# Queries and keys of an attention block in f16 parts under a power-of-two scale

## The chip, the cores and the metric

The kernel runs on one core of a Trainium2 chip. The metric is the time of one execution in microseconds. The kernel before takes 1478.6 us (median of three runs, 1477.98 to 1478.81).

## What is computed

Tokens x (2048 of width 128, held transposed) go through four residual blocks, each on a layernorm of x: a channel attention with GELU, a SwiGLU with int weights over 127, an attention with 16 heads of 64, and the same SwiGLU once more. The change touches the third:

```python
qkv = x @ W_w.T + W_b
Q, K, V = jnp.split(qkv, 3, axis=-1)
q, k, v = map(split_heads, (Q, K, V))          # 16 heads, DH = 64
dots = jnp.einsum('bhik,bhjk->bhij', q, k) * DH ** -0.5
attn = jax.nn.softmax(dots, axis=-1)           # over all 2048 keys
out = jnp.einsum('bhij,bhjk->bhik', attn, v)
return out.transpose(0, 2, 1, 3).reshape(b, n, H * DH) @ out_w.T + out_b
```

## The kernel before

Products that need more than one pass's precision are made of two parts, high and low. Every matmul of the scores has f32r operands, p and v have f16 ones. For a head, `k1`, `k2`, `q1` and `q2` are tiles of 128 rows (two times 64) and 2048 columns; two matmuls, `k1`'(q1) and `k2`'(q2), summed in PSUM, give the scores with their low parts and with a shift per query, which lies in the first row of `q2` against a row of ones in the first row of `k2`. The shift comes from the maxima of the keys' products with one another: 64 matmuls k1 by k2 (L571) and a reduce of each on VectorE (L981), then one transpose (L573) and an addition (L991).

The attention runs in ticks. There are 64 ticks in a pair of heads and 8 pairs, so 512 in all. In tick p, TensorE does up to three side jobs, the scores of 256 keys by 512 queries (L585 and L586, twice each, 512 columns), and the product with v of tick p - 3: 24 f16 matmuls of 64 or 65 columns (L598 to L602). ACT takes two Exps of each tick's scores, one to fp32 (`p32`, L792) and one to f16 (`p_hi`, L796). POOL subtracts them to `p_lo` (L1122), save in places 29 and 30 of a head and every third tick of the last head, which VectorE does (L1015). The side jobs prepare the next head: four projections (`proj`, three f32r matmuls L472 to L474; VectorE writes k and q at L974 and L975), the 64 maxima, spread two or three a tick over places 3 to 28, the shift at place 29, and for each pair four transposes and four output projections in fp32 (`turn`, `out`).

The order on each engine is written out by hand, with semaphores. `scores` of tick p waits for the Exps of tick p - 2 (two score buffers), `times_v` for p_lo of tick p - 3, a side job for the reader of its PSUM bank (three banks). `p32`, `p_hi` and `p_lo` have four buffers. SP's queue holds the loads of weights and the copies between k1, k2, q1 and q2 (`spread`, `spread_lo`, `place_shift`). POOL splits each next head's weights (`split_wkq`, L1108 and L1110) after its p_lo of place 8; for the first two heads VectorE does it (L957, L958).

Before the attention: the first block to about 83 us, `swiglu(0)` (98.7 to 128.6; twelve steps of two 3-matmul products, and a down projection after the steps 4, 7 and 10 and at the end), a layernorm, the first head's projections, then the projection of all v between which the first head's 64 maxima lie. The SwiGLUs borrow the tiles k1, k2, q1 and q2 for their f32r weights and activations. The first tick starts at 207 us, the last head at 1356 us; a layernorm and `swiglu(1)` end the kernel.

Of the kernel before, what the change touches and what calls it, by code (L numbers as in the profile page):

```python
# [36 lines left out]
P = 128  # L37
EPS = 1e-5
BLK = 512
# [18 lines left out]
DOWN_BANK = (0, 1, 0, 3)  # L58
LOW_DVE = (29, 30)
AUX_BANKS = (5, 6, 7)  # L60

# [56 lines left out]
def block_program(nc, a):  # L118
# [8 lines left out]
    with ExitStack() as ctx:  # L127
# [16 lines left out]
        ident, centre, mean, first_row = (consts[:, i, :] for i in range(4))  # L144
        columns = sb("columns", [P, 5 + HD + 8])
        bq, p1b, p2b, out_b, temp = (columns[:, i:i + 1] for i in range(5))
        kv_bias8, v_bias = columns[:, 5:5 + HD], columns[:, 5 + HD:]
        eps = sb("eps", [P, 1])

        k1 = [sb(f"k1_{i}", [P, T], F32R) for i in range(2)]
        k2 = [sb(f"k2_{i}", [P, T], F32R) for i in range(2)]
        q1 = [sb(f"q1_{i}", [P, T], F32R) for i in range(2)]
        q2 = [sb(f"q2_{i}", [P, T], F32R) for i in range(2)]
        v_flat = sb("v_all", [P, H2 * NT * VW], F16)
# [12 lines left out]
        neg_max = sb("neg_max", [P, NT])  # L169
        shift = sb("shift", [NT, P], F32R)  # L170
        rden = sb("rden", [P, 4])
# [34 lines left out]
        ints, w32 = (ff_w.bitcast(t).rearrange("p (j c) -> p j c", c=P) for t in (I32, F32))  # L206
        w_hi, w_lo = (w[:, 0:3 * FH * P].rearrange("p (j c) -> p j c", c=P) for w in (k1[0], q1[0]))

        def h_parts(i):

            r = i % H_RING
            if r == 4:
                return k1[0][:, 3 * BLK:], q1[0][:, 3 * BLK:]
            return k2[0][:, r * BLK:(r + 1) * BLK], q2[0][:, r * BLK:(r + 1) * BLK]


        wv_hi, wv_lo = q2[1][:, 0:2 * BLK], q2[1][:, 2 * BLK:4 * BLK]
        woT = p_lo[:].rearrange("p r n -> p (r n)").bitcast(F32)[:, 0:1024].rearrange("p (j c) -> p j c", c=C)
# [39 lines left out]
        v_in = [sem(f"v_in{i}") for i in range(2)]  # L258
        wo_in = sem("wo_in")
        kq_split = sem("kq_split")  # L260
        k2_in = [sem(f"k2_in{b}") for b in range(NB)]
# [69 lines left out]
        def _(sp):  # L331
# [30 lines left out]
            def spread(i, n):  # L362

                for b in range(NB):
                    cols = slice(b * BLK, (b + 1) * BLK)
                    sp.wait_ge(kq_split, n * NB + b + 1)
                    sp.dma_start(f32(k2[i][DH:P, cols]), f32(k1[i][0:DH, cols])).then_inc(k2_in[b], 16)
                    if b % 2:
                        if b == NB - 1 and (not isinstance(n, int) or n):
                            sp.wait_ge(shift_in, n * 16)  # L370
                        cols = slice((b - 1) * BLK, (b + 1) * BLK)
                        sp.dma_start(f32(q1[i][0:DH, cols]), f32(k1[i][DH:P, cols])).then_inc(q1_in, 16)
                        sp.dma_start(f32(q1[i][DH:P, cols]), f32(k1[i][DH:P, cols])).then_inc(q1_in, 16)
                sp.wait_ge(q1_in, n * 64 + 64)
                sp.dma_start(f32(shift[:]), f32(k1[i][0:1, :]).rearrange("o (t n) -> o t n", t=NT)).then_inc(k_row_in, 16)

            def spread_lo(i, n, max_done):

                for b in range(NB):
                    cols = slice(b * BLK, (b + 1) * BLK)  # L380
                    sp.wait_ge(aux_done, max_done(b))
                    sp.dma_start(f32(k1[i][DH:P, cols]), f32(q2[i][0:DH, cols])).then_inc(k_lo_in, 16)

            def place_shift(i, n):
                sp.wait_ge(shift_ready, n + 1)
                sp.wait_ge(k_lo_in, n * 64 + 64)
                sp.dma_start(f32(q2[i][0:1, :]).rearrange("o (t n) -> o t n", t=NT), f32(shift[:])).then_inc(shift_in, 16)

# [52 lines left out]
        def _(pe):  # L441
# [28 lines left out]
            def product(out, a_hi, a_lo, b_hi, b_lo, start=True, stop=True):  # L470
# [3 lines left out]
                return pe.matmul(out, a_hi, b_lo, start=False, stop=stop)  # L474

            def swiglu(f, k):

                n = NB * FH

                def down(b):  # L480
                    if b == 2:
                        pe.wait_ge(x_new, NB * (f + 1) + 1)
                    for j in range(FH):
                        if b == NB - 1 and j:
                            keep_warm(1, 2)
                        pe.wait_ge(h_lo_done, n * f + FH * b + j + 1)
                        w = 2 * FH + j
                        last = product(ps[:, DOWN_BANK[b], :], w_hi[:, w, :], w_lo[:, w, :], *h_parts(FH * b + j),
                                       start=(j == 0), stop=(j == FH - 1))
                    last.then_inc(down_done, 1)  # L490

                pe.wait_ge(w_lo_ready, f + 1)
                for i in range(n):
# [211 lines left out]
        def _(act):  # L705
# [106 lines left out]
        def _(dve):  # L812
# [15 lines left out]
            def layernorm(k):  # L828
# [6 lines left out]
                for b in range(NB):  # L835
                    dve.wait_ge(spread_std, NB * k + b + 1)
                    nc.vector.tensor_tensor(xnT[:, cols(b)], ps[:, 4 + b, :], xnT[:, cols(b)], ALU.mult
                                            ).then_inc(normed, 1)

            def swiglu(f):  # L840
                n = NB * FH
# [18 lines left out]

# [93 lines left out]
            def split_wkq(i, loaded):  # L954

                dve.wait_ge(w_in[i], loaded)
                link(nc.vector.tensor_copy(wkq_hi[:], wkq[:]))  # L957
                nc.vector.tensor_tensor(wkq_lo[:], wkq[:], f32(wkq_hi[:]), ALU.subtract  # L958
# [7 lines left out]
            def take(job, bank, m, n):  # L966
# [4 lines left out]
                if kind == "proj":  # L971
                    b = job[2]

                    link(nc.vector.tensor_scalar(k1[i][:, cols(b)], src, bkq[i][:], None, ALU.add))  # L974
                    nc.vector.scalar_tensor_tensor(q2[i][:, cols(b)], src, bkq[i][:], f32(k1[i][:, cols(b)]),  # L975
                                                   ALU.add, ALU.subtract).then_inc(aux_used, 1)
                    dve.wait_ge(aux_used, m + 1)
                    dve.sem_inc(kq_split)
                elif kind == "max":
                    t, kb = max_operands(job[2])  # L980
                    ins = nc.vector.tensor_reduce(maxes[:, t, kb:kb + 1], src, AX, ALU.max).then_inc(aux_used, 1)  # L981
                    if job[2] == 4 * NT - 1:
                        dve.wait_ge(aux_used, m + 1)
                        link(nc.vector.tensor_reduce(row_max[:], maxes[:], AX, ALU.max))
                        nc.vector.tensor_scalar(neg_max[:], row_max[:], -1.0, P_SCALE * DH ** 0.5, ALU.mult, ALU.add
                                                ).then_inc(neg_max_ready, 1)
                elif kind == "shift":
                    if not (isinstance(n, int) and n < 0):
                        dve.wait_ge(shift_in, n * 16 + 16)
                    dve.wait_ge(k_row_in, 16 if isinstance(n, int) and n < 0 else n * 16 + 32)  # L990
                    nc.vector.tensor_tensor(shift[:], src[0:NT, 0:P], f32(shift[:]), ALU.add).then_inc(aux_used, 1)  # L991
                    dve.wait_ge(aux_used, m + 1)
# [60 lines left out]
        def _(pool):  # L1053
            def ones_row(i):

                nc.gpsimd.memset(k2[i][0:DH, :].bitcast(F32), 0.0).then_inc(zeros_done, 1)
                pool.wait_ge(zeros_done, 2 - i)
                nc.gpsimd.memset(k2[i][0:1, :].bitcast(F32), 1.0).then_inc(ones_done, 1)

# [10 lines left out]

            w_parts(0)
            for u in range(3):
                kv_u = kv[:, 4 * u:4 * u + 4, :]
# [107 lines left out]
```

## Time and profile before

| what | us |
|---|---|
| median of three runs | 1478.6 |
| the profiled execution, its own time | 1481.73 |
| its span | 1479.8 |
| TensorE, share of the span busy | 96% |
| VectorE | 71% |
| ACT | 74% |
| POOL | 77% |

The span is that of the instructions; the execution's own time has 1.9 us more around it. PE is TensorE's matmuls, PEld its weight loads (they overlap matmuls), DVE VectorE, ACT ScalarE, POOL GpSimd, SP the engine that issues most DMAs. A matmul's duration in a row is longer than the time for which it holds the array, since matmuls are pipelined: the pace is the difference of two starts. The granted clock is a share of 2.4 GHz.

### The profile page before, as it was taken

Reading aid. Unit: us, or ns where it says so; the run is one execution under the profiler, and the core shown is the slowest. Engines: PE = TensorE matmul, PEld = TensorE weight load, DVE = VectorE, ACT = ScalarE, POOL = GpSimd, SP = SyncE. Lnnn points to the kernel's source line nnn. Section 1 sums busy time; section 2 is a strip of 40 time slices with the busy share of each in tenths; the row PEclk is TensorE's granted clock in tenths of the full one; section 3 lists DMA queues with packets and bytes.
Section 4 is the critical chain, followed back from the end, with each engine's and each line's share of the span. In section 5 each row is a group of like instructions: output and inputs, shape, how many; then the busy total and the mean of one; then the engine's idle time right before and its main releaser. Section 6 shows DMA issues by size and latency. Waiting matters only on the chain.

```text
span 1479.8 us, 37795 instructions
## 1 busy us (share of the span) xinstructions
PE 1422.5 (96%) x16346; PEld 1087.5 (73%) x16346; DVE 1049.4 (71%) x1559; ACT 1088.1 (74%) x1196; POOL 1137.7 (77%) x589
## 2 busy tenths in 40 slices
PE   5798889999999999999999999999999999999988
PEld 2544567787777877887787777777777878777746
DVE  5754877777778777777777777777777777775333
ACT  1244578887787878787887788778877887789944
POOL 2324769897888788888988798879887988788655
PEclk8799899999999999999999999999999999999998
DMA  3000220211111020202020202020202020110000
GB/s 96 0 1 2 51 75 18 46 31 34 45 27 50 13 66 11 66 9 66 13 64 13 66 9 68 9 70 9 67 10 61 17 52 22 45 32 25 2 1 29
DMA packets 30805, 51.41 MB, mean 35 GB/s; under 512 B 8112, under 2 KB 14768, under 8 KB 30640
## 3 DMA queue, kind: packets, MB, share of 16 engines
q1 hardware_dynamic: 28272, 47.69, 12.9%
q8 instruction: 128, 2.10, 0.6%
q10 hardware_dynamic: 2368, 1.32, 0.3%
q14 instruction: 37, 0.30, 0.1%
HBM read 5.67 MB, written 1.05 MB: 5 GB/s over the span
## 4 chain that ended last, share of the span: by engine, by line
PE 84%; DVE 8%; POOL 4%; issue 2%; DMA 1%; ACT 0%; SPq 0%; ACTq 0%; POOLq 0%; DVEq 0%
PE ps L571 16%; PE ps L585 16%; PE ps L586 15%; PE ps L598 8%; PE ps L600 8%; PE ps L602 8%; DVE maxes L981 3%; POOL p_lo L1122 3%; PE ps L472 2%; PE ps L474 2%; PE ps L473 2%; PE ps L578 2%; PE ps L448 1%; PE ps L576 1%; PE ps L459 1%
## 5 line engine op out<-in xcount | busy, mean ns | idle before, releaser
L1122 POOL TENSOR_TENSOR p_lo<-p,p_hi 128x1024 f16<-128x1024 f32 x472 | 1009.5, 2145 | 193.0 <-ACT p_hi L796 179.5
L981 DVE TENSOR_REDUCE maxes<-ps 128x1 f32<-128x512 f32 x1024 | 693.2, 691 | 169.0 <-PE ps L571 161.1
L792 ACT ACTIVATE p<-ps 128x1024 f32<-128x1024 f32 x512 | 528.3, 1032 | 223.0 <-PE ps L586 222.6
L796 ACT ACTIVATE p_hi<-ps 128x1024 f16<-128x1024 f32 x512 | 525.8, 1027 | 0.0
L598 PEld LDWEIGHTS ps<-v_head,p_hi 128*128 128x128 f16 x4096 | 373.5, 96 | 128.2 <-issue 112.7
L598 PE MATMUL ps<-v_head,p_hi 128*128 128x65 f16 x4096 | 433.1, 194 | 2.8 <-POOL p_lo L1122 1.9
L600 PE MATMUL ps<-v_head,p_hi 128*128 128x64 f16 x4096 | 430.0, 195 | 0.0
L602 PE MATMUL ps<-v_head,p_lo 128*128 128x65 f16 x4096 | 427.3, 192 | 0.0
L585 PE MATMUL ps<-q,k 128*128 128x512 f32 x1024 | 425.3, 415 | 1.9 <-ACT p L781 1.9
L571 PE MATMUL ps<-k 128*128 128x512 f32 x1024 | 422.5, 416 | 3.4 <-DVE maxes L981 1.0
L586 PE MATMUL ps<-q,k 128*128 128x512 f32 x1024 | 403.6, 394 | 0.0
L600 PEld LDWEIGHTS ps<-v_head,p_hi 128*128 128x128 f16 x4096 | 380.3, 97 | 10.8 <-issue 10.3
L602 PEld LDWEIGHTS ps<-v_head,p_lo 128*128 128x128 f16 x4096 | 381.0, 99 | 0.0
L571 PEld LDWEIGHTS ps<-k 128*128 128x128 f32 x1024 | 192.5, 188 | 47.0 <-DVE maxes L981 11.5
L586 PEld LDWEIGHTS ps<-q,k 128*128 128x128 f32 x1024 | 193.6, 189 | 33.1
L585 PEld LDWEIGHTS ps<-q,k 128*128 128x128 f32 x1024 | 194.0, 189 | 25.3 <-issue 2.3
L974 DVE TENSOR_SCALAR k<-ps,bkq 128x512 fp32r<-128x512 f32 x64 | 47.9, 749 | 58.5 <-PE ps L474 57.9
L1015 DVE TENSOR_TENSOR p_lo<-p,p_hi 128x1024 f16<-128x1024 f32 x40 | 51.8, 1311 | 35.0 <-ACT p_hi L796 35.0
L1084 POOL TENSOR_TENSOR xn_lo<-o_sb,xn_hi 128x512 fp32r<-128x512 f32 x12 | 14.9, 1274 | 65.8 <-ACT xn_hi L730 65.8
L1103 POOL TENSOR_TENSOR v_all<-p,v_all 128x512 f16<-128x512 f32 x32 | 36.8, 1165 | 18.6 <-ACT p L781 18.6
L997 DVE TENSOR_TENSOR xT_sb<-ps,xT_sb 128x512 f32<-128x512 f32 x32 | 22.1, 691 | 39.1 <-PE ps L578 39.1
L975 DVE SCALAR_TENSOR_TENSOR q<-ps,bkq,k 128x512 fp32r<-128x512 f32 x64 | 48.1, 751 | 2.3
(129 smaller groups left out, 936.4 us busy)
## 6 DMA issues: line engine op xcount, KB each, us to landing
q<-k SPq DMA_DIRECT2D x64, 256.0 KB, 3.6
v_head<-v_all SPq DMA_DIRECT2D x16, 516.0 KB, 3.1
k<-k SPq DMA_DIRECT2D x64, 128.0 KB, 2.2
k<-q SPq DMA_DIRECT2D x64, 128.0 KB, 2.2
xT_sb<-in_xT SPq DMA_DIRECT2D x4, 256.0 KB, 7.2
wkq<-in_wkq SPq DMA_DIRECT2D x16, 64.0 KB, 2.2
out_xT<-xT_sb SPq DMA_DIRECT2D x4, 256.0 KB, 2.5
v_all<-in_wgu SPq DMA_DIRECT2D x2, 384.0 KB, 5.7
```

The costliest lines, as they stand in the source:

```text
L571: return pe.matmul(out, k1[i][:, t * P:(t + 1) * P], k2[i][:, cols(kb)], start=True, stop=True)
L585: pe.matmul(out, k1[i][:, k], q1[i][:, cols(qb)], start=True, stop=False)
L586: last = pe.matmul(out, k2[i][:, k], q2[i][:, cols(qb)], start=False, stop=True)
L598: pe.matmul(out, p_hi[:, p % RING, w], v_head[i][:, k, 0:DH + 1], start=(k == 0 and t == 0), stop=False, skip_group_check=True)
L600: pe.matmul(out[:, 0:DH], p_hi[:, p % RING, w], v_head[i][:, k, DH + 1:VW], start=False, stop=False, skip_group_check=True)
L602: last = pe.matmul(out, p_lo[:, p % RING, w], v_head[i][:, k, 0:DH + 1], start=False, stop=(k == NT - 1), skip_group_check=True)
L792: nc.scalar.activation(p32[:, p % RING, :], src, ACT.Exp, scale=DH ** -0.5)
L796: nc.scalar.activation(p_hi[:, p % RING, :], src, ACT.Exp, scale=DH ** -0.5).then_inc(hi_done, 1)
L975: nc.vector.scalar_tensor_tensor(q2[i][:, cols(b)], src, bkq[i][:], f32(k1[i][:, cols(b)]), ALU.add, ALU.subtract).then_inc(aux_used, 1)
L981: ins = nc.vector.tensor_reduce(maxes[:, t, kb:kb + 1], src, AX, ALU.max).then_inc(aux_used, 1)
L1015: nc.vector.tensor_tensor(p_lo[:, p % RING, :], p32[:, p % RING, :], p_hi[:, p % RING, :], ALU.subtract).then_inc(lo_dve, 1)
L1122: nc.gpsimd.tensor_tensor(p_lo[:, p % RING, :], p32[:, p % RING, :], p_hi[:, p % RING, :], ALU.subtract).then_inc(lo_pool, 1)
```

## The change

k1, k2, q1 and q2 become f16 tiles. So that their values fit, the weights and biases of q and k of every head are multiplied by one power of two, `kq_scale`. It is found on the chip during the first SwiGLU: all heads' weights are loaded once more (1 MB, `w_sq`), squared on POOL, summed over the columns' channels by 16 matmuls with a column of ones, joined with the biases on VectorE, and the largest value goes over the partitions by a transpose and back by a matmul with a row of ones, with small VectorE steps between (`find_scale`, in steps 1, 3 and 5 of the SwiGLU on both engines). Its inverse square goes into Exp's scale as a column (`exp_scale`), and into the shift (`shift_c`); the row of ones in k2 becomes 2^15. Each head's weights are scaled before they are split, on VectorE or POOL. In the diff, the first `find_scale` and the waits are TensorE's, the second is VectorE's; `split_wkq(i, loaded)` is VectorE's (heads 0 and 1), `split_wkq(g, p)` POOL's (heads 2 to 15). The SwiGLU's weights and activations, which lay in the f32r tiles, get tiles of their own.

```diff
+        k1, k2, q1, q2 = zip(*([sb(f"{n}_{i}", [P, T], F16) for n in ("k1", "k2", "q1", "q2")] for i in range(2)))
...
-        shift = sb("shift", [NT, P], F32R)
+        shift = sb("shift", [NT, P], F16)
...
+            sp.dma_start(w_sq[:], a["wkq"].rearrange("h c m -> c h m")).then_inc(w_sq_in, 16)
...
+            def find_scale(i):
+
+                if i == 1:
+                    pe.wait_ge(w_squared, 1)
+                    for h in range(H2):
+                        last = pe.matmul(ps[:, 1, h:h + 1], w_sq[:, h, :], ones_col, start=True, stop=True,
+                                         skip_group_check=True)
+                    last.then_inc(w_summed, 1)
+                if i == 3:
+                    pe.wait_ge(top_ready, 1)
+                    pe.matmul(ps[0:1, 1, P:2 * P], top[:], ident, start=True, stop=True, skip_group_check=True
+                              ).then_inc(top_turned, 1)
+                if i == 5:
+                    pe.wait_ge(top_found, 1)
+                    pe.matmul(ps[:, 1, 2 * P:2 * P + 1], first_row[0:1, :], top_row[0:1, :], start=True, stop=True,
+                              skip_group_check=True).then_inc(top_spread, 1)
...
+                    if f == 0 and b == 1:
+                        pe.wait_ge(scale_ready, 1)
...
-                    nc.scalar.activation(p32[:, p % RING, :], src, ACT.Exp, scale=DH ** -0.5)
+                    nc.scalar.activation(p32[:, p % RING, :], src, ACT.Exp, scale=exp_scale[:])
...
-                    nc.scalar.activation(p_hi[:, p % RING, :], src, ACT.Exp, scale=DH ** -0.5).then_inc(hi_done, 1)
+                    nc.scalar.activation(p_hi[:, p % RING, :], src, ACT.Exp, scale=exp_scale[:]).then_inc(hi_done, 1)
...
+            def find_scale(i):
+                if i == 1:
+                    dve.wait_ge(w_summed, 1)
+                    link(nc.vector.scalar_tensor_tensor(norm2[:], kq_bias, 2.0, kq_bias, ALU.mult, ALU.mult))
+                    link(nc.vector.scalar_tensor_tensor(norm2[:], ps[:, 1, 0:H2], 2.0 * C, norm2[:], ALU.mult, ALU.add))
+                    nc.vector.tensor_reduce(top[:], norm2[:], AX, ALU.max).then_inc(top_ready, 1)
...
             def split_wkq(i, loaded):
 
                 dve.wait_ge(w_in[i], loaded)
+                nc.vector.tensor_scalar(bkq[i][:], bkq[i][:], kq_scale[:], None, ALU.mult).then_inc(dve_step, 1)
+                nc.vector.tensor_scalar(wkq[:], wkq[:], kq_scale[:], None, ALU.mult).then_inc(dve_step, 1)
+                step_wait(2)
...
-                nc.gpsimd.memset(k2[i][0:DH, :].bitcast(F32), 0.0).then_inc(zeros_done, 1)
+                nc.gpsimd.memset(k2[i][0:DH, :], 0.0).then_inc(zeros_done, 1)
                 pool.wait_ge(zeros_done, 2 - i)
-                nc.gpsimd.memset(k2[i][0:1, :].bitcast(F32), 1.0).then_inc(ones_done, 1)
+                nc.gpsimd.memset(k2[i][0:1, :], ONES).then_inc(ones_done, 1)
...
             w_parts(0)
+            pool.wait_ge(w_sq_in, 16)
+            nc.gpsimd.tensor_tensor(w_sq[:], w_sq[:], w_sq[:], ALU.mult).then_inc(w_squared, 1)
...
             def split_wkq(g, p):
+                i = p // HEAD
+                nc.gpsimd.tensor_tensor(bkq[i][:], bkq[i][:], kq_scale[:], ALU.mult).then_inc(wkq_scaled, 1)
+                nc.gpsimd.tensor_tensor(wkq[:], wkq[:], kq_scale[:].broadcast_to([P, P]), ALU.mult
+                                        ).then_inc(wkq_scaled, 1)
+                pool.wait_ge(wkq_scaled, g * 4 + i * 2 + 2)
                 nc.gpsimd.tensor_copy(wkq_hi[:], wkq[:]).then_inc(wkq_half, 1)
```

## Rows read from the trace of the kernel before

**Rows 1.** The page's head, TensorE's share (us, share, instructions), and the chain by engine.

```profile
span 1479.8 us, 37795 instructions
PE 1422.5 (96%) x16346; PEld 1087.5 (73%) x16346; DVE 1049.4 (71%) x1559; ACT 1088.1 (74%) x1196; POOL 1137.7 (77%) x589
PE 84%; DVE 8%; POOL 4%; issue 2%; DMA 1%; ACT 0%; SPq 0%; ACTq 0%; POOLq 0%; DVEq 0%
```

**Rows 2.** Busy by stretch: from:to, length, engines with counts, clock, DMA share, GB/s.

```profile
98.70:102.30 3.60, 3.54 (x9) 2.79 (x10) 0.38 (x1) 2.24 (x3) 3.60 (x3) 0.57 0.00 0
102.30:128.60 26.30, 25.31 (x104) 19.19 (x103) 9.71 (x15) 14.40 (x25) 15.48 (x13) 0.99 0.00 1
163.90:202.30 38.40, 34.74 (x124) 21.54 (x123) 38.36 (x65) 24.72 (x47) 27.34 (x25) 1.00 0.07 17
207.00:1355.80 1148.80, 1147.28 (x14691) 914.63 (x14692) 872.12 (x1329) 926.93 (x960) 970.91 (x479) 1.00 0.16 39
1355.80:1415.80 60.00, 59.03 (x893) 46.88 (x889) 21.48 (x24) 58.06 (x64) 44.51 (x21) 1.00 0.01 3
```

**Rows 3.** Timeline of TensorE, one tick: start, duration, engine, line, operation.

```profile
701.39 0.48 PE L585 MATMUL ps<-q,k 128*128 128x512 f32 x1
701.71 0.39 PE L586 MATMUL ps<-q,k 128*128 128x512 f32 x1
...
702.63 0.40 PE L571 MATMUL ps<-k 128*128 128x512 f32 x1
702.87 0.20 PE L598 MATMUL ps<-v_head,p_hi 128*128 128x65 f16 x1
...
703.62 0.48 PE L585 MATMUL ps<-q,k 128*128 128x512 f32 x1
```

**Rows 4.** Weight loads: the clock of a stretch, a timeline row, two groups of lines.

```profile
50.00:53.50 3.50, 3.50 (x19) 3.50 (x17) 3.23 (x3) 1.61 (x3) 2.21 (x2) 0.50 0.02 5
...
50.15 3.41 PE L529 MATMUL ps<-columns,p_lo 128*128 128x1 f32 x16
...
L602 PEld LDWEIGHTS ps<-v_head,p_lo 128*128 128x128 f16 x4096 | 381.0, 99 | 0.0
L571 PEld LDWEIGHTS ps<-k 128*128 128x128 f32 x1024 | 192.5, 188 | 47.0 <-DVE maxes L981 11.5 <-issue 1.7 <-DVE xT_sb L997 1.2
```

**Rows 5.** ACT: group of Squares; timeline without and with a column operand, and Exps.

```profile
L723 ACT ACTIVATE p<-ps 128x512 f32<-128x512 f32 x16 | 9.4, 595 | 26.6 <-PE ps L459 26.6
...
13.42 1.06 ACT L723 ACTIVATE p<-ps 128x512 f32<-128x512 f32 x2
...
42.85 0.69 ACT L761 ACTIVATE v_all<-ps,columns 128x512 f32<-128x512 f32 x1 [4.84 <-PE ps L521]
43.43 0.39 ACT L763 ACTIVATE v_all<-v_all,eps 128x128 f32<-128x128 f32 x1
...
1387.08 1.03 ACT L792 ACTIVATE p<-ps 128x1024 f32<-128x1024 f32 x1
...
1388.88 1.06 ACT L792 ACTIVATE p<-ps 128x1024 f32<-128x1024 f32 x1
```

**Rows 6.** Timeline of POOL around one split of a head's weights.

```profile
692.98 0.29 POOL L1108 CAST wkq_hi<-wkq 128x128 fp32r<-128x128 f32 x1
693.35 0.46 POOL L1110 TENSOR_TENSOR wkq_lo<-wkq,wkq_hi 128x128 fp32r<-128x128 f32 x1
693.77 8.56 POOL L1122 TENSOR_TENSOR p_lo<-p,p_hi 128x1024 f16<-128x1024 f32 x4
```

**Rows 7.** Timeline ahead of the attention: POOL, TensorE's wait, VectorE's first maxima.

```profile
46.15 2.35 POOL L1075 TENSOR_TENSOR v_all<-v_all 128x1024 f32<-128x1024 f32 x1 [23.50 <-DVE v_all L912]
...
150.13 1.79 POOL L1058 MEMSET k<- 1x2048 f32 x1
...
152.03 0.77 PE L472 MATMUL ps<-xn_hi,wkq_hi 128*128 128x512 f32 x1 [10.14 <-POOL k L1058]
...
163.90 16.24 DVE L981 TENSOR_REDUCE maxes<-ps 128x1 f32<-128x512 f32 x27
```

More of the change, by code:

```diff
@@ L59 @@
 LOW_DVE = (29, 30)
+KQ_LIMIT = 2.0 ** 11
+ONES = 2.0 ** 15
 AUX_BANKS = (5, 6, 7)
@@ L144, in block_program @@
         ident, centre, mean, first_row = (consts[:, i, :] for i in range(4))
-        columns = sb("columns", [P, 5 + HD + 8])
+        columns = sb("columns", [P, 5 + HD + 8 + H2])
         bq, p1b, p2b, out_b, temp = (columns[:, i:i + 1] for i in range(5))
-        kv_bias8, v_bias = columns[:, 5:5 + HD], columns[:, 5 + HD:]
+        kv_bias8, v_bias, kq_bias = columns[:, 5:5 + HD], columns[:, 5 + HD:13 + HD], columns[:, 13 + HD:]
         eps = sb("eps", [P, 1])
[L152 to L155, printed above, removed]
+        ones_col = sb("ones_col", [P, 1])[:]
+        with nc.sbuf_tensor("ff_parts", [P, 8 * BLK], F32R) as t, nc.sbuf_tensor("wv_parts", [P, 8 * BLK], F32R) as u:
+            ff_parts, wv_parts = t, u
+        k1, k2, q1, q2 = zip(*([sb(f"{n}_{i}", [P, T], F16) for n in ("k1", "k2", "q1", "q2")] for i in range(2)))
+        w_ff = sb("w_ff", [P, 2, 3 * FH * P], F32R)
+        h_last = sb("h_last", [P, 2, BLK], F32R)
+        w_sq = sb("w_sq", [P, H2, P])
+        top, top_row, kq_scale, exp_scale, shift_c = (
+            sb(n, [P, 1]) for n in ("top", "top_row", "kq_scale", "exp_scale", "shift_c"))
+        norm2 = sb("norm2", [P, H2])
         v_flat = sb("v_all", [P, H2 * NT * VW], F16)
@@ L206, in block_program @@
         ints, w32 = (ff_w.bitcast(t).rearrange("p (j c) -> p j c", c=P) for t in (I32, F32))
-        w_hi, w_lo = (w[:, 0:3 * FH * P].rearrange("p (j c) -> p j c", c=P) for w in (k1[0], q1[0]))
+        w_hi, w_lo = (w_ff[:, i, :].rearrange("p (j c) -> p j c", c=P) for i in range(2))
         def h_parts(i):
@@ L259, in block_program @@
         wo_in = sem("wo_in")
+        w_sq_in, w_squared, w_summed, top_ready, top_turned, top_found, top_spread, scale_ready, wkq_scaled = (
+            sem(n) for n in ("w_sq_in", "w_squared", "w_summed", "top_ready", "top_turned", "top_found", "top_spread",
+                             "scale_ready", "wkq_scaled"))
         kq_split = sem("kq_split")
@@ L386, in place_shift @@
                 sp.wait_ge(k_lo_in, n * 64 + 64)
-                sp.dma_start(f32(q2[i][0:1, :]).rearrange("o (t n) -> o t n", t=NT), f32(shift[:])).then_inc(shift_in, 16)
+                sp.dma_start(q2[i][0:1, :].rearrange("o (t n) -> o t n", t=NT), shift[:]).then_inc(shift_in, 16)
             load_w(0, 0)
@@ L500, in swiglu @@
                         pe.wait_ge(h_done, n * f + i - 2)
+                    if f == 0:
+                        find_scale(i)
                     bank = 2 + 2 * (i % 3)
@@ L854, in swiglu @@
                                             ALU.mult).then_inc(h_done, 1)
+                    if f == 0:
+                        find_scale(i)
                     if j == 2 and b:
@@ L857, in swiglu @@
                 down(NB - 1)
+            nc.vector.memset(ones_col, 1.0)
             nc.vector.memset(eps[:], EPS).then_inc(eps_ready, 1)
@@ L990, in take @@
                     dve.wait_ge(k_row_in, 16 if isinstance(n, int) and n < 0 else n * 16 + 32)
-                    nc.vector.tensor_tensor(shift[:], src[0:NT, 0:P], f32(shift[:]), ALU.add).then_inc(aux_used, 1)
+                    nc.vector.tensor_tensor(shift[:], src[0:NT, 0:P], shift[:], ALU.add).then_inc(aux_used, 1)
                     dve.wait_ge(aux_used, m + 1)
```

41 lines of the change are left out of this document (30 added, 11 removed).

## The prediction

> **What bounds the kernel now.** I read the page first, then busy time by stretch, then the timeline of one tick, because a share of busy time doesn't say which wait ends last. The page puts TensorE at 96% of the span and at 84% of the chain that ended last [rows 1]. The stretches show where the time lies: 480 ticks (heads 0 to 14) fill 207.0 to 1355.8 us, that is 2.393 us a tick, and TensorE is busy for 1147.3 of 1148.8 us, at full clock; ACT has 926.9 and POOL 970.9 there, so both have slack [rows 2]. The last head, 60.0 us, is another matter: no maxima are left to compute, and ACT (58.1) is as full as TensorE (59.0) [rows 2]. 163.9 to 202.3 is VectorE's (38.36 of 38.40): it reduces the first head's 64 maxima [rows 2, 7].
>
> One tick on TensorE shows what a faster operand can win [rows 3]. Six f32r matmuls of 512 columns start at 701.39 to 702.63; from the second on they follow each other by 0.92 / 4 = 0.230 us, but the first holds the array for 0.32. Then 24 f16 matmuls of 64 or 65 columns take 703.62 - 702.87 = 0.75 us, 31 ns each.
>
> **Why the operand's width could matter.** At full clock 65 columns are 27 ns of the 31, so an f16 matmul adds about 4 ns to its columns; 512 columns would be 213 + 4 = 217 ns against 230. The first matmul after an f16 group costs 0.09 more. The trace says what that is: in the group at 50.15, 16 fp32 instructions with one moving column, nothing but weight loads, take 3.41 / 16 = 0.213 us each at a granted clock of 0.50 (the 1.2 GHz level), so 0.107 at 2.4 GHz [rows 4]. Under a 27 ns matmul, 80 ns of such a load stay uncovered, close to the 0.09. An f16 load is covered inside those 31 ns; its row is 99 ns long, the f32r one 188 [rows 4].
>
> **The change part by part.** (a) 512-column matmuls of the 15 heads: 4 x 480 scores and 15 x 64 maxima, 2880 in all. Gain 0.230 - 0.217 = 13.5 ns each: 39 us. No f16 matmul of 512 columns is in the trace; the bounds are 0 and 16 ns (the bare columns), 0 to 46 us. I take 217, since the f16 rows are the nearest of their kind. By the Trainium skill's "TensorE: Matmul & The Clock Gate" (Back-to-back issue gap) a warm 512-column matmul starts every 216 ns; the f32r rows miss that by 14 ns, and with 216 this term would be 3 us larger.
>
> (b) First matmul after each f16 group: 0.32 becomes 0.23 or less, 0.085 of gain over the pitch, x 477: 41 us. Bounds 0 (the 0.09 is a change of group, not a load) and 0.09 (43 us).
>
> (c) Exp takes its scale from a column on the chip instead of a constant. No Exp row shows it, but others do. A Square of 512 columns without a column operand lasts 0.60, and two together 1.06, so the second starts 0.46 after the first. An Identity of the same size with a bias column lasts 0.69, and the next, which has one too, starts 0.58 after it [rows 5]. So 0.09 by the durations and 0.12 by the starts, twice a tick. Back to back ACT now needs 1388.88 - 1387.08 = 1.80 us a tick [rows 5]; with the column 2.0. Bounds 0 and 0.24 a tick; I take 0.2, between the two rows. Where does it show? TensorE's new tick is 0.75 + n x 0.217 with n = 4 + its maxima: 2.05 with two, 2.27 with three, 1.62 with none. Ticks of two or three hide ACT. In each head two or three ticks (places 29 to 31) have no maximum, 0.4 us shorter than ACT; the two score buffers let TensorE be early by some 0.6 once. That leaves 0.4 us in an even head and 0.1 in an odd one (it has an output projection in between): +4 us.
>
> (d) The last head: ACT binds nearly alone. Its 31 ticks up to the last one's start take 31 x 2.0 = 62 against 60.0 now [rows 2], and the last tick's two Exps and the waits around the projections 0.5 more: +2.5 us, where TensorE alone would have saved 4. Bounds: -2 (no column cost) to +5.
>
> (e) Finding the scale, inside the first SwiGLU (98.7 to 128.6), where TensorE runs at 0.57, later 0.99, of the clock and is busy for 28.9 of 29.9 us [rows 2]: whatever enters its queue moves the end. 16 fp32 products with one moving column are 32 instructions: 32 x 0.213 = 6.8 us at the lower clock, 3.4 at the full one [rows 4]. They come after the first two 3-matmul products, in the stretch with clock 0.57, whose rise may then come later: six more 512-column matmuls at double length, 1.2 us. A wait at the fourth product (VectorE's three linked small steps must follow its second multiply) about 1; the later round trip hides behind a down projection; two small matmuls 0.5. Sum +9.5, bounds 4 and 13. The load of 1 MB for it and POOL's squaring (2048 elements, at p_lo's rate about 4.3 us) fall into POOL's 23.5 us of idleness before 46.15 [rows 7]: nothing.
>
> (f) Scaling a head's weights. VectorE's two extra steps before the first maxima, where VectorE binds [rows 2]: +0.4. POOL's split, now 0.79 us of its queue (692.98 to 693.77), gets one 128x128 step like L1110's 0.46, a 128x1 step and a wait, about 0.7 [rows 6]. Queued behind it is the p_lo of the next tick, on which three ticks later a p_hi/p_lo product of TensorE waits. POOL needs 30 x 2.12 + 1.5 = 65 us in a head, TensorE (2.393 - 0.166) x 32 = 71. The delay of 1.4 us after the split is worked off at some 0.06 a tick, and p_lo has time in hand: it is ready 1.3 (scores) + 2.1 (two Exps) + 2.1 = 5.5 us after its tick's start and is needed after three ticks and the scores, 3 x 2.17 + 1.3 = 7.8. I take 0 on the path, bound +1 us a head (15 us).
>
> (g) Small things: less time for the reduce of the last maximum ahead of the shift transpose and for a bank that an output turn shares with a projection, 0.1 us each a head: +2 us. The spreads move half the bytes; TensorE waited for none of them in these heads. POOL's memsets of k2 end a wait of 10.1 us (152.03) and take 1.79 each [rows 7]; at half the bytes that may become 0.9 or stay. I take no change, bound -1.8. VectorE still reads fp32 from PSUM for k and q: nothing.
>
> **Sum.** -39 - 41 + 4 + 2.5 + 9.5 + 0.4 + 2 = -61.6 us. The profiled execution had a span of 1479.8 us and took 1481.7; the median of the runs is 1478.6, 3.1 less. The difference is laid on the median: 1478.6 - 61.6 = 1417 us.
>
> **The rivals.**
> R1, Exp's scale column is free: (c) and (d) fall away, and TensorE's gain in the last head stays, some 9 us less: 1408. For it: Exp might fetch it under its neighbour; against it: the 0.58 beside 0.46 [rows 5]. By the Trainium skill's "ScalarE: Activation LUTs" (What ACT_TABLE_LOAD costs) each pointer operand adds about 93 ns to an ACTIVATE, and neighbours overlap by about as much; that speaks for (c).
> R2, POOL takes the place: its lag after the split doesn't go away before the short ticks 29 to 31, and TensorE waits about 1 us a head: +15, 1432. For it: in these ticks its need (2.10 to 2.14) and TensorE's (2.05 and 2.27 in turn) are nearly the same [rows 3, 6]; against it: 6 us of slack over a head.
> R3, only the uncovered load goes and the 0.230 stays: +39, 1456. For it: 512 f32r columns take 230 [rows 3] even where each load has 213 ns to hide in, which the load's width alone doesn't explain.
> R4, slower: neither (a) nor (b) comes, since 0.230 and 0.09 belong to 512-column streams and to the change of group, not to the load of fp32 weights. All added work stays: +18, 1497. It decides from a gain of 18 / 480 = 38 ns a tick downwards. Against it are the 0.107 us load and the 31 ns pitch.
>
> **How the numbers follow.** The forecast of 1417 (with its own range 1408 to 1426) 0.52, R1 0.12, R2 0.20, R3 0.10, R4 0.05, and 0.01 for a mixture near no change. The range takes in R1 with (a) at its upper end, 1399, and R2 with ACT's upper bound, 1443; R3 and R4 stay outside. Chances (0.2%, some 3 us, is what a measurement can tell from no change): faster 0.94, same 0.01, slower 0.05.
>
> **What would show it.** In the timeline of a tick, 512-column f16 matmuls 217 ns apart and the first after a group no longer 0.32; Exp rows of 1.12 us and 0.98 to 1.01 apart; a last head of 62 us or more; 8 to 11 us between the first and the last product of the first SwiGLU beyond today's. R2 would show as TensorE's idle time put down to POOL p_lo, R3 as 0.230 in the new timeline. The forecast hangs on (a) and (b) most of all: each alone is 40 us, and neither has a row of its own kind before the change.

## The result and the profile after

The changed kernel takes 1453.9 us (median of four runs, 1449.8 to 1455.2) against 1478.7 before (1478.0 to 1483.1): ratio 0.9825, 95% interval 0.9802 to 0.9848, some 26 us faster. The forecast was 1417 with a range of 1399 to 1443. The sign is right; the time lies outside the range, 37 us above the forecast. The profiled execution took 1449.8 us, with a span of 1448.0.

The page after, its head, TensorE's share and the chain by engine (the lines of [rows 1]): TensorE fell from 96% to 93% of the span, and VectorE's share of the chain rose from 8 to 14%, though it does hardly more work.

```profile
span 1448.0 us, 37917 instructions
PE 1349.1 (93%) x16382; PEld 853.6 (59%) x16382; DVE 1057.7 (73%) x1575; ACT 1166.3 (81%) x1196; POOL 1134.7 (78%) x618
PE 78%; DVE 14%; POOL 4%; issue 3%; DMA 1%; ACT 1%; ACTq 0%; DVEq 0%; POOLq 0%
```

Busy time by stretch: the SwiGLU, the ticks of heads 0 to 14, and the last head's 31 ticks, as in [rows 2]; columns as there.

```profile
100.60:138.00 37.40, 35.15 (x149) 27.00 (x150) 12.59 (x26) 16.65 (x28) 19.03 (x15) 0.91 0.00 1
...
218.10:1320.40 1102.30, 1072.15 (x14692) 692.79 (x14693) 874.52 (x1329) 999.52 (x960) 964.82 (x507) 0.99 0.10 26
1320.40:1383.10 62.70, 57.24 (x888) 38.51 (x888) 19.46 (x24) 62.70 (x63) 44.30 (x21) 1.00 0.02 4
```

By stretches of the two profiled executions: up to the first tick 207.1 became 218.1 (+11.0, forecast +9.9); heads 0 to 14 1148.7 became 1102.3 (-46.4, forecast -74); the last head's ticks 60.0 became 62.7 (+2.7, forecast +2.5); the rest +0.9. The miss lies in the heads. There TensorE is idle for 30 us, where before it was for 1.5, and its clock is 0.99 instead of 1.00.

One tick on TensorE shows that what the change was to give did come (the timeline of [rows 3]; 512-column matmuls 0.2158 us apart in the records, the first after the f16 group no later than the others).

```profile
700.73 0.38 PE L604 MATMUL ps<-k 128*128 128x512 f16 x1
700.95 0.38 PE L618 MATMUL ps<-q,k 128*128 128x512 f16 x1
701.16 0.38 PE L619 MATMUL ps<-q,k 128*128 128x512 f16 x1
701.38 0.38 PE L604 MATMUL ps<-k 128*128 128x512 f16 x1
...
702.03 0.38 PE L604 MATMUL ps<-k 128*128 128x512 f16 x1
702.24 0.19 PE L631 MATMUL ps<-v_head,p_hi 128*128 128x65 f16 x1
```

TensorE's list of waits names what took it back (waiter, releaser: us in total, times, longest); before, this wait was 1.4 us, once.

```profile
PE ps L606 <- DVE neg_max L1051: 27.1, 16, 3.3
```

The group of the instruction waited for, in the groups of lines (busy us, mean ns):

```profile
L1051 DVE TENSOR_SCALAR neg_max<-row_max,shift_c 128x16 f32<-128x16 f32 x16 | 39.7, 2484 | 0.6
```

`neg_max` is the negated maximum per query row, 128x16 elements, computed once a head between the last maximum and the transpose of the shift. It takes 2.48 us on the mean, 0.24 at least. Where does that go? The timeline at two heads, POOL and VectorE beside each other, and TensorE after the second (a row merges instructions that follow one another, and counts only those that its window holds):

```profile
495.98 12.93 POOL L1195 TENSOR_TENSOR p_lo<-p,p_hi 128x1024 f16<-128x1024 f32 x6 [0.76 <-ACT p_hi L829]
...
505.14 1.62 DVE L1051 TENSOR_SCALAR neg_max<-row_max,shift_c 128x16 f32<-128x16 f32 x1
...
553.90 27.20 POOL L1195 TENSOR_TENSOR p_lo<-p,p_hi 128x1024 f16<-128x1024 f32 x13
...
577.02 0.22 DVE L1050 TENSOR_REDUCE row_max<-maxes 128x16 f32<-128x64 f32 x1
577.28 3.85 DVE L1051 TENSOR_SCALAR neg_max<-row_max,shift_c 128x16 f32<-128x16 f32 x1
...
577.48 0.38 PE L619 MATMUL ps<-q,k 128*128 128x512 f16 x1
...
581.18 0.28 PE L606 MATMUL ps<-consts,neg_max 128*16 128x128 f32 x1 [3.33 <-DVE neg_max L1051]
...
582.24 0.62 PE L618 MATMUL ps<-q,k 128*128 128x512 f16 x1
582.65 0.63 PE L619 MATMUL ps<-q,k 128*128 128x512 f16 x1
```

The instruction of 577.28 ends at 581.13; POOL's p_lo, which follow one another without a gap (thirteen in the row, twenty in all, from 539.26 on), end at 581.10. The reduce just before it, `row_max`, reads and writes SBUF as well and is not held: 0.22 us beside the same p_lo. And once TensorE works again, its 512-column matmuls stand 0.41 to 0.43 us apart instead of 0.216: after the 3.3 us of idleness the granted clock is at its lower level for a while (0.85 on the mean over the next 10.3 us, first row below; 0.96 across the wait, second row).

```profile
582.20:592.50 10.30, 10.30 (x128) 6.95 (x126) 5.25 (x6) 8.26 (x8) 4.01 (x2) 0.85 0.07 16
...
576.80:582.20 5.40, 2.07 (x36) 1.33 (x33) 4.74 (x5) 3.41 (x4) 4.30 (x3) 0.96 0.05 12
```

The same instruction was there before, and its rows were in the trace: 0.77 and 1.23 us in turn, and in each of the fifteen heads prepared during the ticks it ended 0.03 us after a p_lo of POOL's too. The group of lines of the kernel before, and its timeline at one head, POOL and VectorE:

```profile
L985 DVE TENSOR_SCALAR neg_max<-row_max 128x16 f32<-128x16 f32 x16 | 15.1, 942 | 0.5
```

```profile
502.49 4.35 POOL L1122 TENSOR_TENSOR p_lo<-p,p_hi 128x1024 f16<-128x1024 f32 x2 [0.31 <-ACT p_hi L796]
...
505.64 1.23 DVE L985 TENSOR_SCALAR neg_max<-row_max 128x16 f32<-128x16 f32 x1
```

Theory T, after this reading: `neg_max` reads SBUF and writes SBUF, and cannot start while POOL runs an SBUF operation. Before, POOL waited 0.05 to 0.3 us for ACT's p_hi between most of its operations, so it lost at most the rest of one. Now ticks are shorter and POOL is late from its longer split of the weights, its next operation is always ready, and `neg_max` waits until its run ends. Rivals: the new pointer operand `shift_c` makes it slow; the search for the scale does something; POOL's p_lo holds TensorE itself (R2).

### The profile page after: what moved, and what is told of

It reads as the page before. It is cut to its first block, busy times and chain, and to the rows that moved or that the text cites. A ratio compares the mean times of both kernels' runs of the same rounds, so it can differ in the third digit from the quotient of the medians.

```text
span 1448.0 us, 37917 instructions
## 1 busy us (share of the span) xinstructions
PE 1349.1 (93%) x16382; PEld 853.6 (59%) x16382; DVE 1057.7 (73%) x1575; ACT 1166.3 (81%) x1196; POOL 1134.7 (78%) x618
## 4 chain that ended last, share of the span: by engine, by line
PE 78%; DVE 14%; POOL 4%; issue 3%; DMA 1%; ACT 1%; ACTq 0%; DVEq 0%; POOLq 0%
PE ps L604 14%; PE ps L618 13%; PE ps L619 13%; PE ps L633 8%; PE ps L635 8%; PE ps L631 8%; DVE maxes L1047 5%; POOL p_lo L1195 3%; DVE neg_max L1051 3%; PE ps L484 2%; PE ps L486 2%; PE ps L485 2%; PE ps L611 2%; PE ps L460 1%; DVE q L1041 1%
## 5 line engine op out<-in xcount | busy, mean ns | idle before, releaser
L1195 POOL TENSOR_TENSOR p_lo<-p,p_hi 128x1024 f16<-128x1024 f32 x472 | 995.1, 2136 | 155.4 <-ACT p_hi L829 146.2
L1047 DVE TENSOR_REDUCE maxes<-ps 128x1 f32<-128x512 f32 x1024 | 671.5, 689 | 120.2 <-PE ps L604 116.5
L825 ACT ACTIVATE p<-ps,exp_scale 128x1024 f32<-128x1024 f32 x512 | 576.4, 1126 | 101.7 <-PE ps L619 77.1
L829 ACT ACTIVATE p_hi<-ps,exp_scale 128x1024 f16<-128x1024 f32 x512 | 573.6, 1120 | 0.0
L618 PE MATMUL ps<-q,k 128*128 128x512 f16 x1024 | 392.4, 383 | 7.7 <-ACT p_hi L829 5.9
L604 PE MATMUL ps<-k 128*128 128x512 f16 x1024 | 386.3, 381 | 7.0 <-DVE maxes L1047 6.3
L619 PE MATMUL ps<-q,k 128*128 128x512 f16 x1024 | 391.7, 382 | 0.0
L604 PEld LDWEIGHTS ps<-k 128*128 128x128 f16 x1024 | 99.6, 98 | 109.4 <-DVE maxes L1047 15.2
L619 PEld LDWEIGHTS ps<-q,k 128*128 128x128 f16 x1024 | 100.8, 98 | 90.7 <-issue 2.5
L618 PEld LDWEIGHTS ps<-q,k 128*128 128x128 f16 x1024 | 100.6, 98 | 72.8 <-ACT p_hi L829 8.7
L1040 DVE TENSOR_SCALAR k<-ps,bkq 128x512 f16<-128x512 f32 x64 | 47.9, 748 | 52.4 <-PE ps L486 51.8
L1041 DVE SCALAR_TENSOR_TENSOR q<-ps,bkq,k 128x512 f16<-128x512 f32 x64 | 48.1, 751 | 2.3
```

The lines of the kernel that those rows point to most:

```text
L604: return pe.matmul(out, k1[i][:, t * P:(t + 1) * P], k2[i][:, cols(kb)], start=True, stop=True)
L618: pe.matmul(out, k1[i][:, k], q1[i][:, cols(qb)], start=True, stop=False)
L619: last = pe.matmul(out, k2[i][:, k], q2[i][:, cols(qb)], start=False, stop=True)
L1195: nc.gpsimd.tensor_tensor(p_lo[:, p % RING, :], p32[:, p % RING, :], p_hi[:, p % RING, :], ALU.subtract).then_inc(lo_pool, 1)
```

## The experiments

**e1: the operand through PSUM.** In the changed kernel the sum of the maxima goes to the PSUM bank of the last maximum, and `neg_max` reads it there; the bank is given back after that, instead of after the maximum.

```diff
...
-link(nc.vector.tensor_reduce(row_max[:], maxes[:], AX, ALU.max))
-nc.vector.tensor_scalar(neg_max[:], row_max[:], -1.0 / ONES, shift_c[:], ALU.mult, ALU.add
...
+link(ins)
+link(nc.vector.tensor_reduce(src[:, 0:NT], maxes[:], AX, ALU.max))
+nc.vector.tensor_scalar(neg_max[:], src[:, 0:NT], -1.0 / ONES, shift_c[:], ALU.mult, ALU.add
...
+dve.wait_ge(neg_max_ready, n + 2)
+dve.sem_inc(aux_used)
```

> The changed kernel, but the reduced maxima of a head are written to PSUM (into the bank of the last maximum, released after) and neg_max is computed from there, no longer from SBUF to SBUF. Theory A (neg_max waits for a gap in POOL's p_lo work, because it needs something that POOL holds; TensorE then stands still and runs at the lower clock after): neg_max falls from 1.6 and 3.85 us to about 0.3 in every head, TensorE's waits for it (27 us) nearly vanish, the periodic falls of the clock go too, and the time falls by 40 to 45 us to about 1412. Theory B (its column operand shift_c is slow): neg_max keeps 1.6 to 3.8 us, time within 3 us of 1454. Theory C (the wait is only a sign of lateness; another engine, ACT or POOL, would bind in its place): neg_max falls but the time stays above 1435.

Measured: 1414.8 us (1414.5 to 1417.5), 0.9555 of before (0.9537 to 0.9573); against the changed kernel's 0.9825 that is 40 us. Heads 0 to 14 take 1065.8 us instead of 1102.3 and never fall to the lower clock. So 36.5 us of the gain lie there. Another 4.0 are in the closing layernorm and SwiGLU (60.9 us from the last tick's start against 64.9), where e1's records have 3.4 us at the lower clock level and the changed kernel's 13.7. In e9 below, with the same short `neg_max`, that stretch has 13.7 again and takes 64.4, so these 4 can't be put down to `neg_max`. e1's first tick comes 5.2 us later (see (e) below). The timeline of e1 at the same head (POOL, VectorE), and its list of waits:

```profile
548.38 27.20 POOL L1199 TENSOR_TENSOR p_lo<-p,p_hi 128x1024 f16<-128x1024 f32 x13
...
571.79 0.23 DVE L1053 TENSOR_SCALAR neg_max<-ps,shift_c 128x16 f32<-128x16 f32 x1
```

```profile
PE ps L606 <- DVE neg_max L1053: 1.5, 1, 1.5
```

POOL's run is the same (twenty p_lo in all, 41.82 us against 41.84), and `neg_max` starts and ends in the middle of one of them. So POOL need not be faster or earlier; what matters is where VectorE's operand lies.

**e3: the shift as a number**, in place of the pointer operand `shift_c[:]`; nothing else.

> The changed kernel with the constant of the shift as a number in the instruction instead of the column shift_c; nothing else differs. Theory A: neg_max stays at 1.6 and 3.85 us, time 1450 to 1455. Theory B: neg_max falls to the 0.77 and 1.23 us of the kernel before, time about 1415.

Measured: 1453.95 us in one run.

```profile
L1051 DVE TENSOR_SCALAR neg_max<-row_max 128x16 f32<-128x16 f32 x16 | 39.6, 2477 | 0.5
```

2477 ns against 2484: the pointer operand has no part in it.

**e8: a gap in POOL's queue.** VectorE also takes the p_lo of place 27, so that POOL is idle when `neg_max` comes. Its operands stay in SBUF.

```diff
-LOW_DVE = (29, 30)
+LOW_DVE = (27, 29, 30)
```

> The changed kernel with p_lo of place 27 of each head on VectorE too, so POOL has a gap just before neg_max, which itself is untouched (SBUF to SBUF, with its column). Theory A: neg_max falls to 0.3 to 1 us and TensorE's wait with it; 1412 to 1425, less sure since VectorE gets 1.2 us more a head just behind neg_max. Theory B: neg_max keeps its length, 1450 or more.

Measured: 1415.3 us in one run. POOL's run ends at 572.06, its next p_lo starts at 573.44, and `neg_max` lies between:

```profile
559.49 12.57 POOL L1195 TENSOR_TENSOR p_lo<-p,p_hi 128x1024 f16<-128x1024 f32 x6
573.44 2.35 POOL L1195 TENSOR_TENSOR p_lo<-p,p_hi 128x1024 f16<-128x1024 f32 x1 [1.38 <-ACT p_hi L829]
...
572.44 0.23 DVE L1051 TENSOR_SCALAR neg_max<-row_max,shift_c 128x16 f32<-128x16 f32 x1
```

Two edits that have nothing in common but the collision give the same 0.23 us and the same total within 1 us. It is shown that POOL's p_lo hold `neg_max` as long as it reads SBUF, and that this costs 36.5 us in the heads. When the hold ends, T's last step, is another matter (e7).

**e5: no search for the scale.** No `w_sq` load, no squaring, no `find_scale`; the three columns are set to constants, the weights are still scaled by them.

```diff
-sp.dma_start(w_sq[:], a["wkq"].rearrange("h c m -> c h m")).then_inc(w_sq_in, 16)
...
+nc.vector.memset(kq_scale[:], 16.0)
+nc.vector.memset(exp_scale[:], DH ** -0.5 / 256.0)
+nc.vector.memset(shift_c[:], 256.0 * P_SCALE * DH ** 0.5 / ONES).then_inc(scale_ready, 1)
...
-nc.gpsimd.tensor_tensor(w_sq[:], w_sq[:], w_sq[:], ALU.mult).then_inc(w_squared, 1)
```

> The changed kernel without the search for the scale: the 1 MB load, POOL's squaring and the small steps on TensorE and VectorE are left out, the three columns are set to constants by memsets. The search cost 9.5 us by the prediction's step (e); the traces put 11.0 us between the two kernels at the first tick. Expected 1454 - 10.5 = 1443.5, if the later work is only shifted; neg_max's waits stay.

Measured: 1440.3 us (1440.0 to 1441.3), 0.9725 of before (0.9706 to 0.9744). That is 3 below the expected 1443.5: the search costs 13.5 us by the medians (14.8 by the ratios, whose intervals leave some 4 either way), against the 9.5 of (e); `neg_max` is as it was (3.85 and 1.62), so the search isn't its cause. One part of the 13.5 shows at the very start. VectorE's timeline after, and in e5:

```profile
20.16 6.35 DVE L946 COPY v_all<-v_all 128x128 f32<-128x128 f32 x4
...
29.22 3.34 DVE L867 RECIPROCAL p<-p 128x512 f32<-128x512 f32 x1
```

```profile
20.48 2.93 DVE L944 COPY v_all<-v_all 128x128 f32<-128x128 f32 x4
...
26.10 3.34 DVE L864 RECIPROCAL p<-p 128x512 f32<-128x512 f32 x1
```

POOL's squaring starts at 22.57 and lasts 3.60: four SBUF copies of VectorE's, which stand ahead of the first block's reciprocals, take 3.4 us longer. One by one, the second copy lasts 3.64 us and ends 0.08 us after the squaring; the last two take 0.21 each. It is the same collision as in T, in a place where POOL's own idleness was free and VectorE's time was not. It was there in the kernel before, too: the first of the four copies lasts 2.53 us and ends 0.08 after POOL's subtraction of 2.67 us (L1069), so the 2.93 us of e5 are mostly a wait as well.

**e9: e1 with the squaring later**, after POOL's wait for the keys and values of the first block, when VectorE is idle.

```diff
-pool.wait_ge(w_sq_in, 16)
-nc.gpsimd.tensor_tensor(w_sq[:], w_sq[:], w_sq[:], ALU.mult).then_inc(w_squared, 1)
...
+pool.wait_ge(kv_bd_ready, 1)
+pool.wait_ge(w_sq_in, 16)
+nc.gpsimd.tensor_tensor(w_sq[:], w_sq[:], w_sq[:], ALU.mult).then_inc(w_squared, 1)
```

> Changed kernel with the sum for the shift taken from PSUM (as e1_negmax_psum, 1414.8 us) and one more edit: GpSimd's squaring of 128x2048 weights, which began at 22.6 us beside VectorE's four 128x128 copies of v_all, is issued after the wait for the keys and values, when VectorE has no work. Theory: the squaring held VectorE's copies (2.94 us each before, 6.35 after), so layernorm's reciprocal began 3.4 us later; with it gone the copies take about 2.9 us again, the reciprocal starts near 26 us and the total falls by 2 to 3.4 us, to 1411.5 to 1413. Rival: the copies are short again but another wait at the start (a load, the tokens) ends last, or the search for the scale now ends later by what was gained, and the time stays at 1414.8 or rises by up to 2 us.

Measured: 1410.6 us (1409.3 to 1412.1), 0.9531 of before (0.9511 to 0.9552), 4.2 us below e1 by the medians and a little under the 1411.5 to 1413 expected. The copies and the reciprocal are back where they were, and the squaring runs at 68.89:

```profile
19.85 2.93 DVE L946 COPY v_all<-v_all 128x128 f32<-128x128 f32 x4
...
25.48 3.34 DVE L867 RECIPROCAL p<-p 128x512 f32<-128x512 f32 x1
...
68.89 3.60 POOL L1165 TENSOR_TENSOR w_sq<-w_sq 128x2048 f32<-128x2048 f32 x1 [6.78 <-DVE v_all L1000]
```

The rival, that another wait takes up the gain, falls for the start: the reciprocals stand 3.6 us apart (29.11 and 25.48). The intervals of e1 and e9 overlap, so the 4.2 us of the total are weak, and they are not the squaring alone. In the profiled executions e9's first tick comes 8.8 us earlier (214.5 against 223.3), since its first SwiGLU doesn't lie at the lower clock for as long, and its closing stretch takes 3.5 us more. e9 is the fastest kernel here that still finds its scale.

**e4: Exp's scale column alone**, in the kernel before (`scale=exp_scale[:]` in both Exps, the column set to 1/8).

> The kernel before with one edit: Exp takes its scale from a column, set by a memset. Two Exps a tick become 0.09 us longer each, ACT's back-to-back tick 2.0 instead of 1.81. TensorE's ticks there are 2.22 or more but for places 29 to 31 and the last head: expected 31 x (2.0 - 1.93) + 0.5 = 3 us in the last head and at most 0.5 us a head elsewhere, 1480 to 1489, 1484 most likely. If the column is free, 1478.7.

Measured: 1484.8 us (1481.7 to 1487.6, eight runs), ratio 1.0034 (1.0019 to 1.0049), 5.0 us, as expected. The group of lines of e4; before, it was 1032 ns:

```profile
L793 ACT ACTIVATE p<-ps,exp_scale 128x1024 f32<-128x1024 f32 x512 | 573.8, 1121 | 137.7 <-PE ps L587 122.4
```

**e6: e1 with a number as Exp's scale.**

```diff
-nc.scalar.activation(p32[:, p % RING, :], src, ACT.Exp, scale=exp_scale[:])
+nc.scalar.activation(p32[:, p % RING, :], src, ACT.Exp, scale=DH ** -0.5 / 256.0)
```

> The changed kernel with neg_max from PSUM and a number instead of the column in Exp. Against the one with neg_max from PSUM alone it shows what the column costs in the changed kernel: by (c) and (d) 4 us in the short ticks and 6.5 us in the last head, so about 10 us less, near 1402.

Measured: 1406.1 us (1404.3 to 1408.5), 0.9499 (0.9478 to 0.9521). Against e1 the column costs 8.7 us with the shorter ticks, of the 10 expected (8.3 by the ratios, 4 either way). In the profiled executions: 4.4 in heads 0 to 14 (1065.8 against 1061.4) and 4.1 in the last head's ticks (62.7 against 58.6).

**e7: the f16 tiles alone**: no search, no scaling, numbers in place of all columns. The low parts lose precision here, which changes no instruction.

> The f16 tiles alone: no search for a scale, no scaling of the weights on POOL and VectorE, numbers instead of columns in Exp and in the shift. It leaves the scale out, so the low parts lose precision. By (a) and (b) of the prediction alone 1478.7 - 80 = 1399 and 4 to 5 more us in the last head, 1395. Theory A expects neg_max's wait here as well, but smaller, since POOL has less to do and ACT is faster, so POOL has gaps: 1395 to 1420.

Measured: 1399.3 us (1395.1 to 1400.7), 0.9448 (0.9425 to 0.9470). `neg_max` takes 1.00 and 1.44 us in turn, and TensorE waits 5.3 us for it in all:

```profile
PE ps L603 <- DVE neg_max L1046: 5.3, 9, 1.5
```

So the shorter tick alone doesn't make the wait of 3.85 us. In e5, with scaling and Exp's column but no search, it is there. Which of these two is needed was not tried by itself.

e7 also corrects T's last step, that `neg_max` waits until POOL's run ends. POOL's run is twenty p_lo without a gap here as well, and yet `neg_max` (555.79 to 556.79) ends within it, 0.03 us after the p_lo beside which it was issued:

```profile
516.96 41.89 POOL L1183 TENSOR_TENSOR p_lo<-p,p_hi 128x1024 f16<-128x1024 f32 x20
...
555.79 1.00 DVE L1046 TENSOR_SCALAR neg_max<-row_max 128x16 f32<-128x16 f32 x1
```

What differs is how long the next p_lo had been ready. Its p_hi had ended 0.19 us before it started in these heads, and 0.75 to 0.78 us before in the seven heads of the changed kernel where `neg_max` misses one place between two p_lo. It had also been issued later within its p_lo, 1.15 us after the start against 0.38 to 0.41. Which of the two decides, no run here shows.

**e11: e7 with `neg_max` from PSUM.**

> The f16 tiles alone, without search, scaling and scale operands (as e7_f16_alone, 1399.3 us, whose sums for the shift wait 1.00 and 1.44 us in turn for GpSimd and cost TensorE 5.3 us of waits), with that sum taken from PSUM. The low parts lose precision here. Theory: what is left of the wait goes (sums at 0.23 us), the time falls by about 5 us to 1393 to 1396, and the difference to the kernel before, 84 to 86 us, is the matmuls' shorter pace, the weight loads, and the last head. Rival: in this kernel the wait is no longer on the path that sets the end, and the time stays at 1398 to 1400.

Measured: 1392.9 us (1391.9 to 1393.8), 0.9408 (0.9392 to 0.9424), 6.4 below e7. On 1478.7 that ratio is 87.5 us (85.2 to 89.9), a little over the 84 to 86 expected.

**e2: the kernel before with `neg_max` from PSUM.**

> The kernel before with neg_max from PSUM. There neg_max lasts 0.77 and 1.23 us in turn, 0.5 to 0.9 above its bare 0.29, and TensorE waits for it 0.25 us in every second head: theory A expects 0.3 us and 2 us less, 1476.5, so nearly no change.

Measured: 1478.1 us (1474.3 to 1480.5, ten runs), 0.9979 (0.9966 to 0.9991): 3.1 us, and a `neg_max` of 0.17. The edit that is worth 40 us after the change was worth 3 before it (1 to 5, by the interval).

The pieces add up. F16 tiles, without what the wait was worth before: 87.5 - 3.1 = -84.4. Exp's column +8.7, the search +13.5, the growth of the wait for `neg_max` 39.9 - 3.1 = +36.8. The sum is -25.4; the ratio 0.9825 gives -25.9. With ratios throughout the sum is -24.5, so the closeness of the first is in part chance, and of the 36.8 some 4 are the clock in the closing stretch (e1). The scaling of the weights has no term: e6 and e11, which differ by search and scaling, are 13.2 us apart, as much as the search alone, so it costs next to nothing once `neg_max` reads PSUM.

## Why the prediction was wrong, step by step

**(a) and (b), right.** The forecast gave 39 and 41 us, and 2.5 more of TensorE's own gain in the last head (the 9 us by which R1 lay lower, less the 6.5 of (c) and (d)), 82.5 in all; measured 84.4. In the records of the heads a 512-column f32r matmul after another one starts 231.4 ns later on the mean, an f16 one 215.8: 15.6 ns, not 13.5. The first after a group was at 312 to 318 ns and is at 216, so 0.084 beyond the pace, where 0.085 was taken. By the Trainium skill's "TensorE: Matmul & The Clock Gate" (Back-to-back issue gap) the gap of a warm 512-column matmul by itself is 216 ns, and in a sustained stream about 131. The trace agrees with the first (215.8 in an unbroken stream) and not with the second. The 217 worked out from the 65-column rows was 1 too long. R3 and R4 fall.

**(c) and (d), right in the tick and the total.** Exp takes 1126 and 1120 ns, two Exps 1.99 us of ACT, against 2.0 forecast; the column's 8.7 us against the 9 between R1 and the forecast. R1 falls. By the Trainium skill's "ScalarE: Activation LUTs" (What ACT_TABLE_LOAD costs) a pointer operand adds 93 ns; the rows give 89 and 94 (1032 before, 1121 in e4 and 1126 after), so the trace agrees for Exp from PSUM. The last head's ticks are ACT's: 62.70 busy of 62.70, as (d) had it. But TensorE alone would not have saved 4 there: without the column (e6) they take 58.6 us, not 56, and ACT is busy for 57.8 of them. The column costs 4.1 in the last head, less than the 6.5 that lie between -4 and +2.5.

**(e), mis-sized: 13.5 us, not 9.5, at or above its bound of 13.** Its last sentence failed: that the squaring falls into POOL's idleness and costs nothing. POOL had the time, but VectorE, which shares something with it, had not: 3.4 us at the reciprocal. The terms on TensorE were about right. The sums take 3.91 us in the profiled execution, between the 3.4 and 6.8 forecast, and the SwiGLU grew from 29.9 us [rows 2] to 37.4.

```profile
103.33 3.91 PE L493 MATMUL ps<-ones_col,w_sq 128*128 128x1 f32 x32
```

Where the clock's rise falls later, it costs more than the 1.2 us taken for it. In e1's profiled execution the stretch 102.7 to 116.4 has the lower level throughout (0.50), and the SwiGLU takes 40.2 us; before, the same stretch of time had 1.00. The windows of e1:

```profile
102.40:142.60 40.20, 38.41 (x149) 30.16 (x150) 12.67 (x26) 16.63 (x28) 18.98 (x15) 0.83 0.00 1
102.70:116.40 13.70, 13.70 (x50) 12.10 (x48) 1.98 (x3) 3.01 (x5) 3.98 (x4) 0.50 0.00 1
```

The profiled execution of the changed kernel didn't have that (first tick at 218.1; 223.3 in e1, 221.9 in e3), and it is also 4 us under its median. That its unprofiled runs had it is likely, not shown. Where it is there, the SwiGLU's 10.3 us and the 3.4 of the copies make 13.7; from e3's first tick to e5's (208.2) it is 13.7 as well.

**(f), right on p_lo, and yet where the loss begins.** The split takes 1.4 us of POOL's queue (0.8 before), as forecast; after it, in the heads with the long wait, p_lo still has 0.8 to 1.4 us in hand, and TensorE waits for it 2.4 us in all. In e1, where TensorE no longer stands still, this shrinks to 0.13 us at place 28. So R2, POOL in the way by p_lo, fell as it stood, though narrowly. But R2 asked the right question: does POOL's lag go away before the places 29 to 31? It doesn't. POOL needs 2.09 us from p_lo to p_lo back to back, a tick with two maxima is 2.03. The step took p_lo as the only thing that a late POOL can hold up. POOL also held up VectorE's `tensor_scalar` and copies from SBUF to SBUF, however small.

**(g), the step that failed.** It gave the shift's transpose 0.1 us a head for "less time for the reduce of the last maximum". It did not look at the instruction between, whose group row said 942 ns on the mean where the smallest of the sixteen was 292 ns. An instruction that takes three times its own least duration may be waiting for something, and this one ended 0.03 us after a p_lo in fifteen of its sixteen places. The price now: 3.3 us of TensorE in every second head, plus the lower clock after it. The seven heads with the long wait are 4.2 to 5.6 us longer than in e1 (75.1 against 70.6 us, say; the others 72.2 against 71.8), 33.0 of the 36.5 us between 1102.3 and 1065.8. Of them 7 x 3.3 = 23 are the wait itself. Behind these waits 30.7 us lie at the lower clock; e1 has none in its heads, and the kernel before 3.4 us, at its first ticks. That the other 10 us are this clock fits, as TensorE does half its work there, but was not tried apart.

The rule was to be had. By the Trainium skill's "SBUF — State Buffer" (Who interferes with whom) VectorE's copies and `tensor_scalar` from SBUF to SBUF can take a pair of ports that GpSimd uses too, and whoever issues first shuts the other out for the whole instruction. The traces agree on who is affected (`tensor_scalar` 3.85 us and a copy 3.64, beside a busy POOL) and not always on how long. The 3.85 us span more than one p_lo (2.14): in seven heads the second p_lo went first, although `neg_max` had been issued 1.7 us before it. That an operand in PSUM avoids the wait is shown by e1 (0.23 us).

The range missed because R2, the rival in which POOL takes the place, was priced by p_lo alone: the upper end of 1443 had R2 and ACT in it, and no case in which an operation that is small in itself stops TensorE once a head. The lower end is a slip of 2 us, without effect here: R1 with (a) at its upper end gives 1408 - 7 = 1401, and 1399 needs (b) at its own as well.

## What to carry to other kernels

Before an engine is made faster, look in the groups of lines for instructions whose mean is well above their least duration, and whether they end with an instruction of another engine: here one waited for a gap on POOL, and a tighter schedule took that gap away. Where VectorE and POOL work side by side, a small VectorE copy or `tensor_scalar` from SBUF to SBUF on TensorE's path should read PSUM, or stand where POOL is idle by order; here that is worth 36.5 us in the heads for one operand of 128x16. Idle time of POOL isn't free for new work if VectorE's copies run at the same time. A TensorE wait of 3.3 us was followed here by the lower clock each time, which probably makes up the other 10 us of what the seven heads lost.

## What was not expected of the hardware

- VectorE's operation can wait over two of POOL's. Where POOL had waited for ACT, a gap of 0.05 us between two p_lo was enough for `neg_max` to get in (before, 583.77 to 583.83; after, in the heads with 1.62 us, 506.73 to 506.78). Where POOL's records overlap, it got in when the next p_lo had been ready for 0.19 us (e7) or 0.18 us (the last of the changed kernel's sixteen), and didn't when it had been ready for 0.7 us or more; whether that decides is open.
- Whether VectorE is shut out hangs on where its operand lies: 128x16 elements in 0.23 us from PSUM, 3.85 from SBUF, beside the same run of POOL's. And on the operation: `row_max`, a reduce from SBUF to SBUF, takes 0.22 us beside it.
- A memset of POOL's of 2048 elements a row takes 1.79 us in f16 as in f32 [rows 7]: half the bytes gave nothing.
